# First graph layer's aggregation in three fp32r passes over high and low parts instead of one fp32 pass

## The diff under test

The aggregation is made of three fp32r passes over rounded high parts and low remainders. ScalarE makes the high part of `adjT` out of PSUM in two copies of 128x512, one behind `half_ghn` and one behind `nmp_hi`, and that of `h0` behind the four activations that write `h0`. VectorE makes the low part of `h0` behind `nmp_lo`, GpSimd that of `adjT` ahead of `bias_x`. For the first pairs these stand in the prologue; there the `split_h0(1)` of VectorE stands ahead of step 0, and so does the wait in it.

```diff
@@
         h0 = sb("h0", [P, TILES, P])
+        h0_hi = sb("h0_hi", [P, TILES, P], F32R)
+        h0_lo = sb("h0_lo", [P, TILES, P], F32R)
+        adjT_hi = sb("adjT_hi", [P, 2, NT, N], F32R)
+        adjT_lo = sb("adjT_lo", [P, 2, NT, N], F32R)
         uT = sb("uT", [P, COLS])
@@
-            def aggregate(n, q):
...
-                pe.wait_ge(h0_ready, n + 1)
-                pe.wait_ge(adjT_copied, TILES * (n + 1))
+            def aggregate(n):
...
+                pe.wait_ge(h0_hi_ready, n + 1)
+                pe.wait_ge(adjT_hi_ready, 2 * (n + 1))
+                passes = ((h0_hi, adjT_hi), (h0_hi, adjT_lo), (h0_lo, adjT_hi))
                 for b in range(2):
-                    for mt in range(NT):
-                        last = pe.matmul(ps_u[:, b * N:(b + 1) * N], h0[:, b * NT + mt, :], adjT[q][:, b, mt, :],
-                                         start=mt == 0, stop=mt == NT - 1)
+                    for k, (left, right) in enumerate(passes):
+                        if b == 0 and k == 1:
+                            pe.wait_ge(adjT_lo_ready, 2 * (n + 1))
+                        if b == 0 and k == 2:
+                            pe.wait_ge(h0_lo_ready, n + 1)
+                        for mt in range(NT):
+                            last = pe.matmul(ps_u[:, b * N:(b + 1) * N], left[:, b * NT + mt, :], right[:, b, mt, :],
+                                             start=(k == 0 and mt == 0), stop=(k == 2 and mt == NT - 1))
                 last.then_inc(u_done, 1)
@@
             keep_busy(6)
-            pe.wait_ge(adjT_copied, TILES)
+            pe.wait_ge(adjT_hi_ready, 2)
             transpose_adj(1, 1)
-            aggregate(0, 0)
+            aggregate(0)
             pe.wait_ge(weights_in[0], 32)
@@
                 if exists(i + 1):
-                    aggregate(i + 1, 1 - q)
+                    aggregate(i + 1)
                 conv(i, 0, 18)
@@
                 if exists(i + 1):
-                    pe.wait_ge(adjT_copied, TILES * (i + 2))
+                    pe.wait_ge(adjT_hi_ready, 2 * (i + 2))
                 distances(i)
@@
+            def split_adj(n, b):
+                act.activation(adjT_hi[:, b], ps_adjT[b].rearrange("p (m n) -> p m n", m=NT),
+                               ACT.Copy).then_inc(adjT_hi_ready, 1)
...
             def relu_h0(n, q):
...
                 last.then_inc(h0_ready, 1)
+                act.wait_ge(h0_ready, n + 1)
+                act.activation(h0_hi[:], h0[:], ACT.Copy).then_inc(h0_hi_ready, 1)
@@
             copy_adj(0, 0)
+            split_adj(0, 0)
+            split_adj(0, 1)
             relu_h0(0, 0)
...
             copy_u(0)
+            split_adj(1, 0)
+            split_adj(1, 1)
             act.wait_ge(weights_in[2], 16)
@@
                                scale=0.5).then_inc(half_ghn_ready, 1)
+                if exists(i + 2):
+                    split_adj(i + 2, 0)
                 act.wait_ge(nmp_done, i + 1)
...
                 if exists(i + 2):
+                    split_adj(i + 2, 1)
                     relu_h0(i + 2, q)
@@
                 combine(n, stats0, parts0, mean0, -1, powers0[:, 0, :], stats0_ready)
...
+            def split_h0(n):
+                dve.wait_ge(h0_hi_ready, n + 1)
+                dve.tensor_tensor(h0_lo[:], h0[:], h0_hi[:].bitcast(F32), ALU.subtract).then_inc(h0_lo_ready, 1)
...
+            def split_adj0(b):
...
+                dve.wait_ge(adjT_hi_ready, b + 1)
+                dve.tensor_tensor(adjT_lo[:, b], adjT[0][:, b], adjT_hi[:, b].bitcast(F32),
+                                  ALU.subtract).then_inc(adjT_lo_ready, 1)
@@
             combine_x(0)
+            split_adj0(0)
+            split_adj0(1)
+            split_h0(0)
             measure_x(1, 1)
@@
             dve.tensor_tensor(hT_lo[0][:], hT[0][:], hT_hi[0][:].bitcast(F32), ALU.subtract).then_inc(hT_lo_ready, 1)
+            split_h0(1)
             dve.wait_ge(vectors_ready, 4)
@@
                 dve.tensor_tensor(nmp_lo[:], ps_nmp, nmp_hi[:].bitcast(F32), ALU.subtract).then_inc(nmp_lo_ready, 1)
+                if exists(i + 2):
+                    split_h0(i + 2)
                 dve.wait_ge(half_ghn_ready, i + 1)
@@
+            def split_adj(n, q):
+                for b in range(2):
+                    pool.wait_ge(adjT_hi_ready, 2 * n + b + 1)
+                    pool.tensor_tensor(adjT_lo[:, b], adjT[q][:, b], adjT_hi[:, b].bitcast(F32),
+                                       ALU.subtract).then_inc(adjT_lo_ready, 1)
...
             pool.memset(ident[:], 0.0).then_inc(pool_prep, 1)
@@
             root_x1(0)
-            pool.wait_ge(hT_lo_ready, 1)
+            pool.wait_ge(xn1_ready, 1)
+            split_adj(1, 1)
             bias_x(1, 1)
@@
                 if exists(i + 2):
+                    split_adj(i + 2, q)
                     bias_x(i + 2, q)
             sweep(pool, step)
```

More of the change, by code:

```diff
@@ L200, in build_program @@
         adjT_copied, h0_ready, uT_ready = sem("adjT_copied"), sem("h0_ready"), sem("uT_ready")
+        adjT_hi_ready, h0_hi_ready, h0_lo_ready, adjT_lo_ready = (sem("adjT_hi_ready"), sem("h0_hi_ready"), sem("h0_lo_ready"),
+                                                                  sem("adjT_lo_ready"))
         hT_hi_ready, hT_ready, c1_hi_ready, c1_ready = sem("hT_hi_ready"), sem("hT_ready"), sem("c1_hi_ready"), sem("c1_ready")
```

## What the kernel has to compute

```python
d = adj.sum(axis=1) ** (-0.5)                      # layer 0
adj_norm = d[:, :, None] * adj * d[:, None, :]
support = jnp.einsum('bnf,fo->bno', input, weight)
output = jnp.einsum('bnm,bmo->bno', adj_norm, support) + bias
...
h = jnp.maximum(_layernorm(x, axis=-1), 0.0)
x = x + _L0_gnn_ref(h, adj, L0_gnn_weight, L0_gnn_bias)
h = jnp.maximum(_layernorm(x, axis=-1), 0.0)
x = x + _L1_gnn_ref(h, adj, ...)                   # convolution, messages, GRU gates
```

## Where the time went without the edit

| what | value |
|---|---|
| median of 3 runs | 420.73 us |
| the profiled execution's own time | 421.77 us |
| its span in the profile | 419.9 us |
| TensorE products busy | 397.8 us, 95% of the span |
| VectorE busy | 285.4 us, 68% |
| ScalarE busy | 248.3 us, 59% |
| GpSimd busy | 192.8 us, 46% |
| chain of waits: share of TensorE | 85% |
| two starts of the convolution, one step apart | 201.10 and 225.10 us |

### Its profile

How to read it: one execution, slowest core, us unless ns; L and a number is a source line. 1 busy time by engine, 2 the same in 40 slices (tenths; PEclk the granted TensorE clock), 3 DMA queues, 4 the chain that set the end, 5 groups by cost and what they waited for, 6 DMA issues and landing times.

```text
span 419.9 us, 8165 instructions
## 1 busy us (share of the span) xinstructions
PE 397.8 (95%) x2732; PEld 366.8 (87%) x2732; DVE 285.4 (68%) x813; ACT 248.3 (59%) x565; POOL 192.8 (46%) x220
## 2 busy tenths in 40 slices
PE   6499899999999999999999999999999999999892
PEld 5389699898989999898989989898999989898791
DVE  3469677584948668594957758594866859484644
ACT  2464665557567565747666565756756564763621
POOL 1625734454454544554463445545454455442310
PEclk9699999999999999999999999999999999999997
DMA  6602003030300203030110303030020300000000
GB/s 191 229 2 75 2 2 101 2 100 2 97 3 17 82 0 100 0 100 0 54 45 0 100 0 100 0 97 2 22 78 0 100 0 27 2 27 0 27 0 27
DMA packets 26927, 19.02 MB, mean 45 GB/s; under 512 B 1440, under 2 KB 26656, under 8 KB 26784
## 3 DMA queue, kind: packets, MB, share of 16 engines
q1 hardware_dynamic: 26096, 18.55, 14.6%
q10 hardware_dynamic: 816, 0.27, 0.3%
HBM read 14.62 MB, written 4.19 MB: 45 GB/s over the span
## 4 chain that ended last, share of the span: by engine, by line
PE 85%; DVE 6%; POOL 3%; issue 2%; DMA 2%; ACT 1%; ACTq 0%; POOLq 0%; DVEq 0%
PE psum L403 33%; PE psum L301 10%; PE psum L303 10%; PE psum L302 10%; PE psum L324 6%; PE psum L360 3%; PE psum L333 3%; PE psum L314 3%; PE psum L339 2%; PE psum L424 2%; DMA bse<-in_bse 2%; PE psum L345 1%; DVE w_lo L778 1%; PE psum L414 1%; POOL rstd L908 1%
## 5 line engine op out<-in xcount | busy, mean ns | idle before, releaser
L955 POOL TENSOR_TENSOR h_minus_n<-hT,n_gate 128x512 f32<-128x512 f32 x15 | 19.0, 1268 | 57.4 <-ACT n_gate L578 57.4
L632 ACT ACTIVATE edges_hi<-edges 128x512 fp32r<-128x512 f32 x32 | 20.2, 633 | 37.3 <-DVE edges L809 37.3
L403 PE MATMUL psum<-c_lo,w_hi 128*128 128x256 f32 x288 | 41.2, 287 | 0.5 <-POOL c_lo L963 0.5
L403 PE MATMUL psum<-c_hi,w_hi 128*128 128x256 f32 x288 | 40.1, 292 | 1.1 <-ACT c_hi L606 1.1
L403 PEld LDWEIGHTS psum<-c_hi,w_hi 128*128 128x128 f32 x288 | 36.7, 189 | 2.1 <-ACT c_hi L606 1.3
L403 PEld LDWEIGHTS psum<-c_lo,w_hi 128*128 128x128 f32 x288 | 36.8, 189 | 0.8 <-POOL c_lo L963 0.8
L403 PE MATMUL psum<-c_hi,w_lo 128*128 128x256 f32 x288 | 37.2, 282 | 0.0
L963 POOL TENSOR_TENSOR c_lo<-c,c_hi 128x512 fp32r<-128x512 f32 x16 | 19.7, 1228 | 37.2 <-DVE yT L796 35.3
L975 POOL TENSOR_TENSOR edges_lo<-edges,edges_hi 128x512 fp32r<-128x512 f32 x16 | 26.5, 1654 | 22.1 <-DVE xn L701 19.5
L324 PE MATMUL psum<-adjT,h 128*128 128x256 f32 x128 | 31.9, 394 | 4.7 <-ACT h L558 4.7
L858 DVE SCALAR_TENSOR_TENSOR rg<-tanh_r,half_ghn 128x512 f32<-128x512 f32 x16 | 11.1, 693 | 36.9 <-ACT tanh_r L645 36.9
(11 more groups left out here) (140 smaller groups left out, 1175.1 us busy)
## 6 DMA issues: line engine op xcount, KB each, us to landing
ADJ<-in_adj SPq DMA_DIRECT2D x32, 256.0 KB, 3.0
X<-in_x SPq DMA_DIRECT2D x15, 256.0 KB, 3.7
out_y<-OUT SPq DMA_DIRECT2D x15, 256.0 KB, 2.3
taps<-in_w SPq DMA_DIRECT2D x1, 1088.0 KB, 9.3
w_f<-in_wih SPq DMA_DIRECT2D x1, 384.0 KB, 7.3
X<-in_x ACTq DMA_DIRECT2D x1, 256.0 KB, 4.1
out_y<-OUT SPq DMA_DIRECT2D x2, 128.0 KB, 2.6
w_f<-in_whh SPq DMA_DIRECT2D x1, 192.0 KB, 7.3
```

Source lines behind the costliest of these rows:

```text
L403: last = pe.matmul(out.rearrange("p (b n) -> p b n", b=2), w(w_lo if part == 2 else w_hi, at), right, start=k in (0, 6 * HALF), stop=k in ...
L632: act.activation(edges_hi[:, b], edges[:, b], ACT.Copy).then_inc(edges_hi_ready, 1)
L955: pool.tensor_tensor(h_minus_n[:], hT[q][:], n_gate[:], ALU.subtract).then_inc(hn_ready, 1)
```

## Forecast, written ahead of the run

The prediction took TensorE to set the steady step. To 420.7 us it added about 2 us for later convolutions over 14 steps and 2.3 us ahead of step 0, giving 425.0 us, range 420 to 429.

## Measured

The edit cost 3.8% of the run time.

The changed kernel takes 437.45 us (median of 4 runs, 436.99 to 437.85) against 421.31 us for the kernel before in the same comparison: a ratio of 1.0383, with a 95% interval of 1.0357 to 1.0408. It is 16.1 us slower.

A forecast was written before the change was run, and what follows sets the result against it.

The forecast's parts named there:

- gate chain: From tanh_r through rg, n_in, n_gate, tanh_z to c_hi, which releases the convolution; claimed no idle time to absorb a delay.
- ScalarE's delay: Three added 128x512 copies on ScalarE each step; claimed tanh_r comes about 0.45 us later.
- that path: From ScalarE's copies through tanh_r and c_hi: convolution some 0.15 us later each step, about 2 us over 14 steps.
- the gain of the passes: TensorE's aggregation as twelve fp32r products instead of 1.54 us a pair; estimated gain between nothing and 0.2 us a pair.
- What bounds the step: The steady step: claimed TensorE sets it, busy almost without a gap from one convolution to the next.
- `c_hi` had 0.3 us of slack: At the convolution: c_hi's first half ready at about 224.72 us, start at 225.10, 0.3 us slack without the semaphore.
- Ahead of the first step: Prologue: VectorE waits for the high part of pair 1's h0, moving feats from 29.55 to about 31.9 us; 2.3 us.

## Looking back

### Why the prediction was wrong

The prediction was 425.0 us, range 420 to 429. The kernel took 437.45. The direction was right and the size was not: a loss of 4 us was forecast, 16.1 came.

**The main cause.** GpSimd's two new 128x512 subtractions for the low part of `adjT` (2.56 us a step) push the addition `xb` behind them into the time in which VectorE computes `rg` in the gate chain. The two instructions exclude each other, and `rg` took 1.77 us instead of 0.69 in 13 of 16 steps. With these subtractions alone left out of the steps, and all other work of the change kept, the kernel took 424.74 us, 12.7 us less. With `xb` only moved to an idle place of GpSimd, and no work left out, it took 428.14 us, 9.3 us less.

**The step that failed.** The prediction followed the gate chain as `tanh_r`, `rg`, `n_in`, `n_gate`, `tanh_z` and `c_hi` with the durations of the kernel before, and asked only when ScalarE and VectorE would reach each. It gave GpSimd's new work no term at all: nothing in its sum says when the two subtractions run, what they push back, or what that meets. `rg` stood in it at its old length. GpSimd, busy 46% of the span before, had room for them, and the harm was done to another engine's instruction. Of the 1.60 us that `nmp_hi` to `n_gate` grew by in a steady step, 0.38 are `tanh_r`'s delay, 0.15 the wait of `rg` behind `h_lo`, and 1.08 the stretching of `rg`.

**ScalarE's delay: right.** 0.45 us was forecast for `tanh_r`, 0.38 came (3.18 us after `nmp_hi` instead of 2.80). With ScalarE's copies alone added to the kernel before, it took 422.88 us, 1.3 us more; 2 us had been forecast for that path with the gain of the passes set against it. Its forecast of 0.15 us a step came as 0.07 (24.04 us against 23.97), and by way of `z_part`, not of `c_hi`.

**What bounds the step: wrong, without harm to the sign.** The prediction said that TensorE sets the step, being busy almost without a gap, and that `c_hi` had 0.3 us of slack. The reading at the convolution was right, 2.08 us from `n_gate` to it where 1.81 is the least. But 0.3 us more lay in the rest of the step: 16.84 us from the convolution to the next `nmp_hi`, where 16.54 is the least. About half of that is a wait of TensorE for VectorE's `xn`, the input of the next pair's transposes, and its row shows no gap there. The gapless row deceives: the kernel before shows 24.0 us of TensorE work in a 24.0 us step, the changed one 23.7 us in 25.0 us, with four fp32 products replaced by twelve. What closed the step before was a loop through VectorE, at 23.99 us: from `nmp_hi` to `z_part` (the product of the update gate), on through VectorE's work for the next pair to `xn`, and over TensorE back to `nmp_hi`. The loop through `c_hi` was 23.40 us, so the slack on that way was 0.6 us (23.97 less 23.40). This shows in a run in which the kernel before got nothing but an `xb` placed into `rg`: `rg` took 1.18 us and the kernel 421.05 us, no more than before. `z_part` stayed where it was too, 7.76 us after `nmp_hi` against 7.86, as it stands behind small instructions of VectorE that wait for TensorE's products and not for `rg`. It is also why GpSimd's subtractions alone added to the kernel before, which stretched `rg` by 0.64 us, cost only 1.6 us (423.5 us). In the change the 1.60 us met the 0.6 us of slack, and 1.0 us a step was left: 13.8 us over 14 steps.

**The gain of the passes: right, and of no use.** Between nothing and 0.2 us a pair was forecast, as an estimate: the product length that it named, 0.14 us, gives 1.68 us for twelve against 1.54, a loss. The twelve followed each other at 0.12 us. From the first product of the messages' inputs to the end of the aggregation it is about 2.32 us in the changed kernel (206.64 to 208.96, the end of the last pair of products put 0.24 us after its start) against 2.44 before (222.66 to 225.10), so about 0.12 us, and at most 0.2, as the first 18 products of the convolution took 0.08 us longer in the kernel before (2.35 against 2.27 us up to the next product). Even without the collision none of it reached the end: with the `adjT` subtractions left out the period was 24.06 us, still 0.09 over the kernel before.

**Ahead of the first step: right mechanism, 0.5 us small.** 2.3 us was forecast, from `feats` moving from 29.55 to 31.9 us behind the new wait of VectorE. `feats` came at 31.41 us, 1.9 us late, and the kernel was 2.8 us behind at the first `nmp_hi`. ScalarE's copies by themselves, those ahead of the first step with them, moved that by 0.07 us.

**What stays open** is how the 2.8 us ahead of the first step divide among the subtractions of VectorE and GpSimd there and the waits for them; no run took these away.

### What to carry to other kernels

Before adding work to an engine with idle time, lay it on the time axis of the others: look for instructions of VectorE with two inputs in SBUF that it, or what it pushes back, will meet on GpSimd, and above all for those in a chain that ends a step. The place of an instruction can matter nearly as much as the work: leaving the two subtractions out gave 12.7 of 16.1 us back, and moving one addition gave 9.3. And a TensorE row with no gaps doesn't prove that TensorE sets the step; add up each loop that passes through it before reading slack off a single wait.

### What the runs showed of the hardware

VectorE and GpSimd took turns with whole instructions. `rg` lasted 1.77 us behind an `xb` that had 1.22 us to go, 1.33 us behind one with 0.78 to go, 1.18 us behind one with 0.62 to go, and 0.69 us alone: each time about 0.55 us more than `xb` still had to go. Two others that take 0.69 us alone did the same: `h_lo` took 1.24 us behind an `adjT_lo` with 0.69 to go, and `edges_lo` 1.10 us behind an `xb` with 0.55 to go. The wait isn't shown as idle time; it is inside the record of the instruction that is held up, and a 128x12 instruction shows 1.27 us. The Trainium skill, page "SBUF — State Buffer", section "Who interferes with whom", describes it as an exclusive lock on a port pair that the two engines share, taken for a whole instruction by whichever issues first, when a VectorE instruction with two SBUF inputs meets a GpSimd instruction that reads SBUF; the trace agrees with the durations above. The same section says that a VectorE instruction with at most one SBUF input, outside the two-port modes, doesn't contend. The trace agrees: `nmp_lo`, with one input in PSUM, took 0.69 us at 227.57 in the changed kernel, in the middle of `hT_lo` on GpSimd (226.78 to 228.08). Small instructions with one input in SBUF did meet GpSimd: the 128x48 cast `k_node` took 1.17 us behind `h_minus_n` in the kernel before, and a 128x8 `TENSOR_SCALAR` 1.25 us with `xb` moved early. No row shows in which mode these two ran.

It goes both ways and it chains. In the changed kernel `h_lo` held `xb` up by 0.45 us and `xb` then held `rg`; with `xb` gone from there, `adjT_lo` held `h_lo` to 1.24 us. An edit that frees 0.5 us of one collision can return nothing where another collision stands on the loop that closes the step. With `xb` moved early the kernel took 428.14 us with `h_lo` and 428.31 us without, while `h_minus_n` held up one of VectorE's small instructions in either case.
